# Cross-attention scores from two float32r parts in 64-row tiles, with the maxima of the next unit beside them

**Trace summary.** How to read it: one execution, slowest core, us unless ns; L and a number is a source line. 1 busy time by engine, 2 the same in 40 slices (tenths; PEclk the granted TensorE clock), 3 DMA queues, 4 the chain that set the end, 5 groups by cost and what they waited for, 6 DMA issues and landing times.

```text
span 1743.2 us, 37404 instructions
## 1 busy us (share of the span) xinstructions
PE 1602.3 (92%) x8918; PEld 557.8 (32%) x8918; DVE 1328.1 (76%) x2812; ACT 1028.2 (59%) x1982; POOL 91.0 (5%) x411
## 2 busy tenths in 40 slices
PE   7069999999999999999999999999999968888899
PEld 4012223333333333333333333333322234332333
DVE  7069989999999999999999999999942076781533
ACT  4000047767776776777777677767788925457433
POOL 0000000000000000000000000000001000000000
PEclk9555579999999999999999999999999977799999
DMA  8555100000003300000420000000001325000000
GB/s 235 73 123 59 21 1 0 0 7 0 0 0 51 42 0 8 0 0 0 60 32 0 7 0 0 10 10 0 0 1 31 55 43 134 1 1 1 0 0 12
DMA packets 26280, 44.32 MB, mean 25 GB/s; under 512 B 3468, under 2 KB 22644, under 8 KB 24588
## 3 DMA queue, kind: packets, MB, share of 16 engines
q1 hardware_dynamic: 26236, 43.76, 13.9%
HBM read 35.95 MB, written 7.82 MB: 25 GB/s over the span
## 4 chain that ended last, share of the span: by engine, by line
PE 79%; DVE 8%; ACT 6%; DMA 4%; issue 3%; ACTq 0%; SPq 0%; DVEq 0%
PE ps L1089 26%; PE ps L1114 20%; PE ps L1103 18%; ACT PR L583 3%; PE ps L1409 3%; PE ps L1378 3%; DMA QU<-qparts 2%; DVE C L1005 2%; DVE PM L829 2%; PE ps L1335 2%; PE ps L1367 2%; PE ps L1354 1%; DMA qparts<-PR 1%; ACT KS L672 1%; PE ps L1125 0%
## 5 line engine op out<-in xcount | busy, mean ns | idle before, releaser
L829 DVE TENSOR_REDUCE PM<-ps 128x388 f32 (+1 forms) x2176 | 1055.0, 552 | 146.5 <-PE ps L1089 138.3
L583 ACT ACTIVATE PR<-ps 128x512 f32<-128x512 f32 (+2 forms) x1792 | 905.9, 591 | 352.3 <-PE ps L1103 293.5
L1089 PE MATMUL ps<-KS,QU 72*128 (+1 forms) x2176 | 726.6, 353 | 60.4 <-DMA QU<-qparts 55.8
L1103 PE MATMUL ps<-QU,KS 99*128 99x512 bf16 x1600 | 586.6, 383 | 9.1 <-ACT PR L583 8.3
L1114 PE MATMUL ps<-PR,VST 128*32 128x512 f32 x3200 | 428.6, 608 | 4.2 <-ACT PR L583 4.2
L1089 PEld LDWEIGHTS ps<-KS,QU 72*128 72x128 bf16 x2176 | 211.8, 98 | 562.6 <-DVE PM L829 271.2
L1103 PEld LDWEIGHTS ps<-QU,KS 99*128 (+1 forms) x1600 | 152.7, 98 | 236.0 <-issue 116.6
L536 POOL COPY VST<-V 128x36 f32 (+1 forms) x400 | 88.1, 220 | 1294.7 <-PE ps L1114 1238.0
L599 ACT ACTIVATE QU<-ps 3x512 bf16<-3x512 f32 x16 | 9.4, 586 | 212.1 <-PE ps L1125 211.9
L1005 DVE TENSOR_REDUCE C<-ps 128x1 f32<-128x128 f32 (+7 forms) x128 | 91.8, 752 | 32.7 <-PE ps L1337 31.6
L1114 PEld LDWEIGHTS ps<-PR,VST 128*32 128x32 f32 x3200 | 63.1, 108 | 118.9 <-issue 95.9
(11 more groups left out here) (147 smaller groups left out, 480.7 us busy)
## 6 DMA issues: line engine op xcount, KB each, us to landing
KS<-kparts SPq DMA_DIRECT2D x36, 402.0 KB
kparts<-KS SPq DMA_DIRECT2D x12, 384.0 KB, 3.1
KS<-in_ctxT SPq DMA_DIRECT2D x12, 256.0 KB, 5.1
KS<-in_padrows SPq DMA_DIRECT2D x2, 1356.8 KB
QU<-qparts SPq DMA_DIRECT2D x72, 32.0 KB
KS<-q2parts SPq DMA_DIRECT2D x18, 128.0 KB
KS<-k2parts SPq DMA_DIRECT2D x18, 128.0 KB
KS<-in_fc1T SPq DMA_DIRECT2D x1, 2048.0 KB, 18.3
```

What stands on the lines that cost most here:

```text
L583: act.activation(dst, src, ACT.Exp).then_inc(S["exp_done"], 1)
L829: dve.tensor_reduce(PM[:, h, qb, at], ps[:, bank, 0:MW], AX.X, ALU.max).then_inc(S["p1_free"], 1)
L1089: pe.matmul(ps[:, bank, 0:MW], QU[0:PROD, u % 3, h, qb * P:(qb + 1) * P], keys[(u // NHALF) % 2][0:PROD, h, bass.ds(k0, MW)], start=True, ...
L1103: pe.matmul(ps[:, bank, :], keys[(u // NHALF) % 2][0:ROWS2, h, bass.ds(kt * P, P)], QU[0:ROWS2, u % 3, h, :], start=True, stop=True).then_ ...
```

**Timings so far.**

- median of three runs: 1739.59 us
- span of the profiled execution: 1743.2 us
- TensorE matmul busy: 1602.3 us (92%)
- VectorE busy: 1328.1 us (76%)
- ScalarE busy: 1028.2 us (59%)
- chain that ended last: PE 79%, DVE 8%, ACT 6%, DMA 4%, issue 3%
- of it: max tiles (L1089), values (L1114), scores (L1103): 26%, 20%, 18%

**Reference program.**

```python
# 1024 query rows, 6404 context rows, width 128, 16 heads of 8
x = x + xattn(layernorm(x), ctx, ctx)           # softmax(q k^T / sqrt(8)) v, then Wo
x = x + ffn(layernorm(x))                       # layernorm, causal self-attention of 16 heads,
                                                # layernorm, 8 experts (512 wide, gelu), top 2
def xattn(q, k, v):
    qh, kh, vh = split(q @ Wq + bq), split(k @ Wk + bk), split(v @ Wv + bv)
    attn = softmax(einsum('bhqd,bhkd->bhqk', qh, kh) * scale, axis=-1)
    return merge(einsum('bhqk,bhkd->bhqd', attn, vh)) @ Wo + bo
```

**Change tried.** Queries and keys are split into two float32r parts; the four products of parts are 32 rows, and three rows for the maximum make 35. Two heads stand in one tensor, at partitions 0 to 34 and 64 to 98, and their matmuls go to the two 64-row tiles of TensorE. A max slot is now two banks, one for each head of a pair, with 512 keys each, reduced by one VectorE instruction; there are two slots (13 chunks, 104 slots a unit). Scores, maxima and values stand in an unrolled order: score, half a slot, score, half a slot, score, half, score, half, then the values of the key tile before. The projections of keys and values stand between the max slots of unit 0, and the keys are staged chunk by chunk. The values' weights are read from V and no longer copied by GpSimd. The tail's scores are two matmuls into one bank.

```diff
+SPLIT = 2
+TERMS = SPLIT * SPLIT * HD
+MROWS = 3
+ROWS = TERMS + MROWS
...
-SLOTS = 4
+SLOTS = 2
...
-ORDER = ((0, "max", 1, "max", 2, "max", "values", "max", 3, "max"),
-         (0, "max", 1, "max", 2, "max", "values", "max", 3, "max"),
-         (0, "max", 1, "max", "max", 2, "max", "values", "max", 3, "max"))
...
+def order1():
+    items = [("ln", 0), ("nx", 0), ("k", 0), ("xt", 0), ("k", 1), ("q", 0), ("k", 2), ("k", 3)]
...
+    slot = lambda u, i, x: [(w, u, i) + divmod(x, PAIRS) for w in ("hi", "lo")]
+    for c in range(CHUNKS):
+        for x in range(QB * PAIRS):
+            items += slot(0, c, x)
+            if x == 1 and c + 4 < CHUNKS:
+                items.append(("k", c + 4))
...
+            if x == 5:
+                items.append(("v", c))
...
+    for u in range(UNITS):
+        for kt in range(KT):
+            a, b = take(1), take(1)
+            items += [("score", u, kt, 0)] + a[:1] + [("score", u, kt, 1)] + a[1:]
+            items += [("score", u, kt, 2)] + b[:1] + [("score", u, kt, 3)] + b[1:]
+            items += held
...
+                items.append(("values", u, kt - 1) if kt else ("values", u - 1, KT - 1))
...
+                if what == "lo":
...
+                    dve.wait_ge(S["p1_ready"], n + 1)
+                    dve.tensor_reduce(PM[:, 2 * t:2 * t + 2, qb, i], ps[:, bank:bank + 2, 0:cwidth(i)], AX.X, ALU.max)\
+                       .then_inc(S["p1_free"], 1)
...
+            def max_half(u, n, i, qb, t, r):
+                g = u // NHALF
+                row = slice(64 * r, 64 * r + ROWS)
+                return pe.matmul(ps[:, 2 * (n % 2) + r, 0:cwidth(i)], QU[row, u % 3, t, qb * P:(qb + 1) * P],
+                                 keys[g % 2][row, t, i * CW:i * CW + cwidth(i)], start=True, stop=True,
+                                 tile_position=(64 * r, 0))
...
+            def score_tile(u, kt, h):
+                n = SPU * u + (h if kt == 0 else 1 + HG * kt + h)
+                if n >= 3:
                     pe.wait_ge(S["exp_done"], n - 2)
+                t, r = divmod(h, 2)
+                row = slice(64 * r, 64 * r + ROWS)
+                pe.matmul(ps[:, score_bank(n), :], keys[(u // NHALF) % 2][row, t, kt * P:(kt + 1) * P],
+                          QU[row, u % 3, t, :], start=True, stop=True, tile_position=(64 * r, 0))\
+                  .then_inc(S["s_ready"], 1)
...
+            def values(u, kt):
+                pe.wait_ge(S["exp_done"], SPU * u + (HG if kt == 0 else 1 + HG * (kt + 1)))
...
                 for h in range(HG):
+                    i = pe.matmul(ps[32 * h:32 * h + VC, ACC, :], V[:, kt, (u // NHALF) * HG + h, :],
+                                  PR[:, (KT * u + kt) % STEP, h, :], start=(kt == 0), stop=False,
+                                  skip_group_check=True, tile_position=(0, 32 * h))
```

More of the change, by code:

```diff
@@ L26 @@
 BF16 = mybir.dt.bfloat16
+F32R = mybir.dt.float32r
 U32 = mybir.dt.uint32
@@ L89, in with_output @@
[L89 to L113, removed]
@@ L116, in output_use, with take @@
-def output_use(u):
-    return first_use(u + 2) + AHEAD if u + 2 < UNITS else first_use(UNITS) + u + 2 - UNITS
+LAG = 3
+cwidth = lambda c: min(CW, SK - c * CW)
+def order1():
+    items = [("ln", 0), ("nx", 0), ("k", 0), ("xt", 0), ("k", 1), ("q", 0), ("k", 2), ("k", 3)]
+    halves = {1: ("ln", 1), 2: ("nx", 1), 3: ("xt", 1), 4: ("q", 1)}
+    slot = lambda u, i, x: [(w, u, i) + divmod(x, PAIRS) for w in ("hi", "lo")]
[4 more added lines that the diff above has]
+                items.append(("k", c + 4))
+            if x == 3 and c in halves:
+                items.append(halves[c])
+            if x == 5:
+                items.append(("v", c))
+    items += [("parts", 0), ("vt", 0)]
+    side = [(u, i, x) for u in range(1, UNITS) for i in range(CHUNKS) for x in range(QB * PAIRS)]
+    held = []
+    def take(weight):
+        got = []
+        while side and weight > 0:
+            u, i, x = side.pop(0)
+            got += slot(u, i, x)
+            weight -= 1 if i < CHUNKS - 1 else 0.5
+            if (i, x) == (CHUNKS - 1, QB * PAIRS - 1):
+                got.append(("parts", u))
+                if u == UNITS - 1:
+                    held.append(("rows", u))
+            if (i, x) == (0, 2):
+                held.append(("rows", u - 1))
+        return got
+    items += take(3) + [held.pop()] + take(2 * LAG - 3)
+    for u in range(UNITS):
[4 more added lines that the diff above has]
+            items += held
+            held.clear()
+            if kt or u:
+                items.append(("values", u, kt - 1) if kt else ("values", u - 1, KT - 1))
+            if u and kt == 0:
+                items.append(("end", u - 1))
+            if kt == 0:
+                items.append(("tail", u))
+            if u and kt == 1:
+                held.append(("out", u - 1))
+            if u == UNITS - 1 and kt in WAY_AT:
+                items.append(("way", WAY_AT.index(kt)))
+            if u == UNITS - 1 and kt in SQRT_AT:
+                items.append(("sqrt", SQRT_AT.index(kt)))
+    return items + [("values", UNITS - 1, KT - 1), ("end", UNITS - 1), ("out", UNITS - 1)]
@@ L122, in unit2 @@
+WAY_AT = (5, 8, 20, 23)
+SQRT_AT = (11, 17)
+ITEMS1 = order1()
+SLOTTED1 = [x for x in ITEMS1 if x[0] in ("hi", "rows", "out")]
+USE1 = {x: n for n, x in enumerate(SLOTTED1)}
+maxima_use = lambda u: USE1["rows", u]
+output_use = lambda u: USE1["out", u]
+PROJ = [x for x in ITEMS1 if x[0] in ("k", "v", "vt", "nx", "xt")]
+PROJ_USE = {x: n for n, x in enumerate(PROJ)}
+score_bank = lambda n: 4 + n % 3
+proj_bank = lambda x: score_bank(PROJ_USE[x])
 def unit2(u):
@@ L422, in _ @@
[L422 to L423 removed]
+                    put(X[:, half_blocks[1], :], xs[:, half_blocks[1], :], x_in[1])
+                    put(wv[:, :], A["Wv"], S["wv_in"])
+                    put(identb[:, :], A["identb"], S["const_in"])
             def stage_queries(u):
                 g, half = divmod(u, NHALF)
[L428 to L432, removed]
@@ L459, in _ @@
-            put(QU[PROD:ROWS1, :, :, :].rearrange("r a h n -> r (a h n)"), A["zrows"], S["zrows_in"])
-            stage_queries(1)
-            stage_queries(2)
-            for n in ("bo", "l1w", "l1b", "l2w", "l2b", "bv2", "bo2"):
+                for i in range(SPLIT):
+                    src = qparts[i, g * HG * HD:(g + 1) * HG * HD, half * QH:(half + 1) * QH]\
+                        .rearrange("(t r d) n -> r d t n", t=PAIRS, d=HD)
+                    for j in range(SPLIT):
+                        for r in range(2):
+                            row = 64 * r + (SPLIT * j + i) * HD
+                            put(QU[row:row + HD, u % 3, :, :].bitcast(F32), src[r], qu_in[u % 3])
@@ new lines, in stage_keys, with stage_tail @@
+            def stage_keys(g, a, w, s):
+                for j in range(SPLIT):
+                    src = kparts[j, g * HG * HD:(g + 1) * HG * HD, a:a + w]\
+                        .rearrange("(t r d) n -> r d t n", t=PAIRS, d=HD)
+                    for i in range(SPLIT):
+                        for r in range(2):
+                            row = 64 * r + (SPLIT * j + i) * HD
+                            put(keys[g % 2][row:row + HD, :, a:a + w].bitcast(F32), src[r], s)
+            def stage_tail():
+                for j in range(SPLIT):
+                    src = kparts[j, :, KT * P:SK].rearrange("(g t r d) n -> t r d g n", g=NG, t=PAIRS, d=HD)
+                    for i in range(SPLIT):
+                        for h in range(HG):
+                            t, r = divmod(h, 2)
+                            row = 64 * r + (SPLIT * j + i) * HD
+                            put(TK[row:row + HD, :, t, 32 * h:32 * h + TAIL].bitcast(F32), src[t, r], S["tk_in"])
@@ new lines, in _ @@
+            store_keys(0)
+            first_stage(0)
+            store_queries(0)
+            stage_queries(0)
+            for c in range(1, CHUNKS):
+                store_keys(c)
+                if c >= 2:
+                    first_stage(c - 1)
+                if c == 7:
+                    store_queries(1)
+                    stage_queries(1)
+                    stage_queries(2)
+            first_stage(CHUNKS - 1)
+            sp.wait_ge(S["ones_set"], 5 + 2 * HG)
+            stage_tail()
@@ L520, in _ @@
         def _(pool):
+            pool.memset(QU[32:64, :, :, :].bitcast(F32), 0.0).then_inc(S["ones_set"], 1)
+            pool.memset(QU[96:128, :, :, :].bitcast(F32), 0.0).then_inc(S["ones_set"], 1)
+            for c in range(CHUNKS):
+                for r in range(2):
+                    pool.memset(keys[0][64 * r + TERMS:64 * r + ROWS, :, c * CW:c * CW + cwidth(c)].bitcast(F32), 1.0)\
+                        .then_inc(S["key_ones"], 1)
+            pool.wait_ge(S["key_ones"], 2 * CHUNKS)
@@ L529, in _ @@
-            pool.wait_ge(S["v_out"], VG)
-            def stage(u, kt, slot):
-                if u or not (isinstance(kt, int) and kt < STEP):
```

(183 more changed lines are left out.)

529 lines of the change are left out of this document (165 added, 364 removed).

**Effect.** Change in run time: +5.6%.

The changed kernel takes 1835.51 us (median of four runs, 1833.88 to 1848.16) against 1741.1 us for the kernel before in the same rounds: 1.056 times as long, 95% interval 1.0516 to 1.0604. The profiled execution spans 1834.4 us; the one of before spans 1743.2 us.

What follows compares the result with a forecast made beforehand. VectorE's reductions were to set the steady loop's pace at 2.48 us per key tile, against 2.86 us. From 1740 us, 133 us for seven units and 50 us for the start gave 1557, stated as 1555 us; range 1470 to 1645 us.

Steps and rivals of the forecast that it cites:

- what float32r in two row tiles costs: TensorE, per key tile: float32r matmuls stream like the bf16 score, 0.22 us, row tiles overlapping; 0.88 + 1.07 = 1.95 us.
- the way to a slower kernel: TensorE: float32r takes twice the columns' time without row-tile overlap; 4.6 us per key tile, about 2300 us; chance slower 0.10.
- the reductions: VectorE, per key tile: two reductions of 1024 columns at 1.18 us replace 5.3 of 388 columns; 2.36 us against 2.7.
- Every term of the loop: Steady key-tile loop: VectorE 2.36 us, TensorE 1.95 us, plus 0.1 us for two slots and the value group's hold.
- the start: Before the first scores: maxima interleaved with staging by chunk bring them from near 235 to near 185 us, 50 us saved.
- the key tile at full clock: Steady loop: VectorE sets the pace at 2.36 us plus 0.1 us, given as 2.48 us, against 2.86 us before.
- the last unit stays at ScalarE's pace: Last unit, which has scores only: stays at ScalarE's pace, with no saving or loss counted.
- The seven units: Seven units of 50 key tiles: 0.38 us saved on each of 350 key tiles, 133 us in all.
- a loop kept at 2.8 us: Steady loop: loads or missing overlap keep it at 2.8 us; said to lie within the range 1470 to 1645 us.

**Why the prediction was wrong.**

The prediction was 1555 us, a gain of about 11%; the kernel became 5.6% slower. What was right and what failed:

**Right: what float32r in two row tiles costs.** I took a float32r matmul of 512 columns at 0.22 us and the two 64-row tiles as overlapping. The trace shows a score and a max matmul starting at the same instant, and at full clock the third score of a key tile 0.24 us after the second (224.71 and 224.95 us in the kernel with a burst of float32 products ahead of the first scores), so a pair costs TensorE little more than the 0.22 us of one bf16 stream of 512 columns. The forecast of the way to a slower kernel (twice the columns' time and no overlap, 2300 us) did not happen; the kernel became slower in a way for which the forecast had no sum.

**Right: the reductions.** One VectorE reduction of 1024 columns was estimated at 1.18 us; it takes 1.18 us (2.36 us for two), and VectorE's busy time fell from 1328.1 to 1221.9 us.

**Wrong, and the main cause: TensorE's clock was taken for granted.** Every term of the loop used durations of a stretch at full clock. The changed kernel is granted half its clock through all of unit 0, whose key tile takes 4.09 us instead of 2.65 us, and through most of the last unit (mean 0.57, and 202.6 us instead of 115.8 us before). TensorE is not idle there: it is busy in 149.3 of 150 us in unit 0. What keeps the clock low is how few rows the matmuls of scores and maxima take: with only their contraction widened from 35 to 64 rows in each tile (zeros on the query side, the same instructions and the same columns), the granted clock in unit 0 is 1.00, and the kernel takes 1697.8 us instead of 1835.5 us, 0.974 of the time of the kernel before (0.969 to 0.980). So the few rows cost 138 us through the clock, more than the whole loss of 94 us; with 64 rows the change is a gain of 2.0 to 3.1%. The value weights, narrowed from 32 to 9 columns by the same change, are not the cause: with 32 columns again and 35 rows the kernel takes 1833.0 us. Nor are pauses: in the same 150 us of unit 0 TensorE was busy for 138.7 us with 64 rows, at 1.00, and for 149.3 us with 35 rows, at 0.50. And the loop with 35 rows could keep a full clock that it had not raised by itself: with eight float32 products over 128 rows ahead of the first scores, unit 0 held 0.99 with 35 rows and the kernel took 1770.4 us. In the kernel before, whose contractions have 72 and 99 rows, the loop of scores and maxima ran at 1.00 from its first tens of microseconds. One stretch of it gave a warning: ahead of the first scores its maxima alone, with 72 rows, ran at 0.50 although TensorE was busy for 72.69 of 75 us:

```profile
130.00:205.00 75.00, 72.69 (x161) 16.70 (x160) 75.00 (x161) 0.00 (x0) 0.00 (x0) 0.50 0.40 47
```

The forecast had the mean clock of 0.72 from 130 to 330 us before it and allowed for a low clock in the start only.

The Trainium skill, "TensorE: Matmul & The Clock Gate", section "What's actually happening", says that a hardware monitor lets the array have its full clock by how busy TensorE has been. This case's trace bears that out only with an addition: busy in time was not enough (149.3 of 150 us at 0.50), the rows that a matmul uses counted as well.

**Wrong in size: the key tile at full clock.** I said 2.48 us, set by VectorE at 2.36 us plus 0.1 us. It takes 2.65 us, set by a round that crosses two engines: value group 0.98 us, the first score after it 0.44 us until its exp can start, the exp 0.61 us, the fourth score, which waits for that exp because three banks serve four scores, and the max matmul beside it 0.49 us, and the waits between them. A unit from one closing product to the next takes 138 us with 64 rows (148.8 us before), where the forecast's 19 us saved in each would have left 130 us. Moving the value products between the second and third score, with 64 rows, changed nothing (1695.7 us against 1697.8 us), and the chain of waits in its trace is the same round. VectorE is not the cause, since a key tile of the last unit, without reductions of maxima, takes 2.64 us at the full clock too. That a fourth bank would shorten the round is argued, not shown.

**Wrong: the last unit stays at ScalarE's pace.** The kernel before used a free max bank as a fourth score bank in its last unit, and took 115.8 us. The change has three banks there too, and even with 64 rows, at a mean clock of 0.87, it takes 154.3 us. The forecast did not price this line of the diff. At the full clock a key tile there takes the 2.64 us of the round, against 1.97 us with four banks in the kernel before:

```profile
1348.50 1.04 PE L1103 MATMUL ps<-QU,KS 99*128 99x512 bf16 x4
...
1350.47 1.05 PE L1103 MATMUL ps<-QU,KS 99*128 99x512 bf16 x4
```

Over 50 key tiles that is about 33 us. At the low clock a key tile takes 4.09 us, and nine of them stand in one stretch of 37 us, about 13 us more; both are estimates from these rows. Their sum of 46 us is more than the 38.5 us between the two last units; the kernel before also had a lower clock for a short time there (0.89 from 1300 to 1330 us). No run changed the number of banks. In the changed kernel, with 35 rows, most of the last unit stands at the low clock, and it takes 202.6 us.

**Wrong in size: the start.** I had the first scores at 185 us instead of 235 us; they came at 217.5 us (first exp; 233.4 us before). The maxima of unit 0 did end near the forecast, with the reduction that ends at 188.5 us; then come about 20 us of a wait that I did not see in the diff, told in the last section, and 7.6 us from the last cast of the maxima to the first exp, for which the forecast had no term.

Put together, the kernel with 64 rows, whose mean clock is near that of before (0.917 and 0.922), spans 1688.4 us, 133 us more than forecast. First scores: 214.1 us against 233.4 us before, a gain of 19 us where 50 was forecast (31 us of the miss). The seven units from the exp of unit 0's tail to that of the last unit: 971.0 us against 1044.2 us, a gain of 73 us where 133 was forecast (60 us). From there to the last unit's closing product: 152.7 us against 112.0 us, where no change was forecast (41 us). The rest of the miss is within 6 us.

The range was also mis-stated: a loop kept at 2.8 us saves 350 x 0.06 = 21 us, which with the 50 us of the start gives 1669 us, above the upper bound of 1645 us that was said to hold this case.

**What to carry to other kernels.**

Packing heads into row tiles with a short contraction cuts TensorE's streams, but it can cost TensorE its full clock (here a key tile then took 4.09 us and not 2.65 us): after such a change, read the granted clock by stretch before anything else, and if it is low while TensorE is busy, try filling the unused rows with zeros, which cost no time here. A stretch of the kernel before that already runs at the low clock while TensorE is busy is the warning. When a ring of PSUM banks is smaller than the group that passes through it, look for the round (product, its consumer, the product that waits for the bank) before adding up the engines' shares.

**What the hardware showed that I had not expected.**

Rows of zeros count. The 29 added rows of each tile multiply by zero (the query side is zero; the key side holds ones or old numbers, and no run had zeros on both sides), and the loop's granted clock went from 0.50 to 1.00 in unit 0, while 23 more columns of real data in each value product changed nothing (0.50 and 0.51).

The same loop can live at either level. At 35 rows in each tile it stayed at 0.50 for 200 us in unit 0, held 0.99 in units 1 and 2, and held 0.99 in unit 0 after a burst of 8.6 us. In the changed kernel the rise came at the boundary of units 0 and 1: the closing product of unit 0 (128 rows, 128 columns, float32) starts at 428.0 us, and the first score matmul with the short duration of 0.50 us stands at 432.4 us. In the last unit, too, two rises followed matmuls over 128 rows: in the changed kernel such products start at 1373.7 us and short scores (0.49 us) return at 1379.4 us; in the kernel with 64 rows the times are 1259.5 and 1261.9 us. One fall there followed a pause: with 64 rows TensorE stood idle for 2.86 us until 1223.35 us, while ScalarE loaded tables ahead of the exps, and the scores after it took 0.79 us. The traces show this order of events, and not what set off each rise or fall.

GpSimd held VectorE up. Before the first scores two casts of 128x16 elements took 9.86 and 10.58 us in the changed kernel; the third of the same form took 0.18 us. The timelines of VectorE and GpSimd there:

```profile
188.96 9.86 DVE L780 CAST C<-C 128x16 bf16<-128x16 f32 x1
198.86 0.17 DVE L781 TENSOR_TENSOR C<-C 128x16 f32<-128x16 f32 x1
199.07 10.58 DVE L780 CAST C<-C 128x16 bf16<-128x16 f32 x1
...
209.89 0.18 DVE L782 CAST C<-C 128x16 bf16<-128x16 f32 x1
```
```profile
188.02 21.58 POOL L588 MEMSET KS<- 3x12808 f32 x2 [152.77 <-PE ps L1188]
```

The first cast ends at 198.82 us and the second at 209.65 us; the two memsets, 10.79 us each, end near 198.81 and 209.60 us. So each cast seems to have waited for a memset to end, and the maximum rows of unit 0, and with them the first scores, came about 20 us later. The Trainium skill, "GPSIMD Engine Reference", section "1. Specifications", says that GpSimd's SBUF interfaces are shared with VectorE, and that instructions of VectorE in a 2-port mode or with two SBUF inputs contend for them. This trace agrees for a cast inside SBUF, though it does not show in which mode the cast ran; the subtraction between the two casts, which has two SBUF inputs, took its usual 0.17 us at 198.86 us, while the second memset ran. No run here took the memsets away.
